# Routing weights of experts 4 to 7 of the first image pair spread through DRAM, and the closing adds moved from GpSimd to VectorE

### What is the reference?

```python
logits = xf @ gate_w + gate_b
probs = softmax(logits)
top2_vals, top2_idx = top_k(probs, 2)
cw = zeros((N, E)).at[arange(N)[:, None], top2_idx].add(top2_vals)   # routing weights
...
for w1, bb1, w2, bb2, we in experts:      # 8 of them
    h = gelu(xf @ w1 + bb1)
    acc = acc + we[:, None] * (h @ w2 + bb2)
```

### What was edited?

Only experts 0 to 3 of the first stream are still spread by TensorE and ScalarE (`PICKED = 4`). Experts 4 to 7 of it take the way through DRAM too, so there are now two writes of rows and five reads (2 and 2 layers, then 2, 2 and 4), each for both images of its pair. On TensorE, `hidden(12)` moves ahead of `second(4)`. GpSimd does 11 of the 16 steps' adds; VectorE does the last five adds, between its last steps and after them.

```diff
-CW_ON_ACT = {0: 7, 1: 7, 2: 9, 3: 9}
-CHUNKS = (2, 2, 4)
-ON_POOL = 12
+CW_ON_ACT = {0: 7, 1: 7}
+PICKED = 4
+CHUNKS = ((0, 4, 2), (0, 6, 2), (1, 0, 2), (1, 2, 2), (1, 4, 4))
+ON_POOL = 11
...
@@ sync
-            sp.wait_ge(S["cwT_ok"], 2)
-            sp.dma_start(scratch[:, :, :].rearrange("i e n -> (i e) n"), cwR[:, :]).then_inc(S["rows_out"], 16)
-            sp.wait_ge(S["rows_out"], 16)
-            at = 0
-            for c, count in enumerate(CHUNKS):
-                for i in range(PAIR):
-                    sp.dma_start(CW[rows_of(i), 1, at:at + count, :]...,
-                                 scratch[i, at:at + count, :]....broadcast_to(
-                                     [C, count * N])).then_inc(S[f"cw_spread{c}"], 16)
-                at += count
+            for j in range(STREAMS):
+                rows = scratch[j].shape[1]
+                sp.wait_ge(S[f"rows{j}_ok"], 1)
+                sp.dma_start(scratch[j][:, :, :].rearrange("i e n -> (i e) n"), cwR[0:PAIR * rows, j, :]).then_inc(
+                    S[f"rows{j}_out"], 16)
+                sp.wait_ge(S[f"rows{j}_out"], 16)
+                for c, (stream, at, count) in enumerate(CHUNKS):
+                    if stream == j:
+                        row = at + rows - E
+                        sp.dma_start(CW[:, j, at:at + count, :].rearrange("p e n -> p (e n)"),
+                                     scratch[j][:, row:row + count, :].rearrange("i e n -> i (e n)").unsqueeze(1).broadcast_to(
+                                         [PAIR, C, count * N])).then_inc(S[f"cw_spread{c}"], 16)
...
@@ gpsimd
-            pool.wait_ge(S["t_ok"], ON_POOL + 2)
-            nc.gpsimd.tensor_tensor(SUM[:, ON_POOL, :], T[:, ON_POOL, :], T[:, ON_POOL + 1, :], ALU.add)
...
@@ vector, shares(0) and by_expert
-                nc.vector.tensor_copy(parts[:, :, 0, :], cw[:, j, :, :]).then_inc(S["cwh_ok"], 1)
+                nc.vector.tensor_copy(parts[:, :, 0, :], cw[:, j, :, 0:PICKED]).then_inc(S["cwh_ok"], 1)
+                nc.vector.tensor_copy(parts[:, :, 2, :].bitcast(F32), cw[:, j, :, PICKED:E]).then_inc(S["cwl_ok"], 1)
...
-                to = (cwT, cwR)[j]
-                nc.vector.tensor_copy(to[:, :], CB[TURNED[j] % 2][0:(CR, PAIR * E)[j], 0:N]).then_inc(S["cwT_ok"], 1)
+                if j == 0:
+                    nc.vector.tensor_copy(cwT[:, :], CB[TURNED[j] % 2][0:CR, 0:N]).then_inc(S["cwT_ok"], 1)
+                rows = (CR, PAIR * E)[j]
+                nc.vector.tensor_copy(cwR[0:rows, j, :], CB[TURNED[j] % 2][0:rows, 0:N]).then_inc(S[f"rows{j}_ok"], 1)
...
@@ vector, the steps
+                if n == 13:
+                    dve.wait_ge(S["t_ok"], 13)
+                    nc.vector.tensor_tensor(SUM[:, 11, :], T[:, 11, :], T[:, 12, :], ALU.add).then_inc(S["tail_ok"], 1)
+                if n == 14:
+                    dve.wait_ge(S["t_ok"], 15)
+                    nc.vector.tensor_tensor(SUM[:, 12, :], T[:, 13, :], T[:, 14, :], ALU.add).then_inc(S["tail_ok"], 1)
+                    dve.wait_ge(S["tail_ok"], 2)
+                    nc.vector.tensor_tensor(SUM[:, 13, :], SUM[:, 11, :], SUM[:, 12, :], ALU.add).then_inc(S["tail_ok"], 1)
+            dve.wait_ge(S["tail_ok"], 3)
+            dve.wait_ge(S["t_ok"], 16)
+            nc.vector.tensor_tensor(SUM[:, 14, :], SUM[:, 13, :], T[:, 15, :], ALU.add).then_inc(S["tail_ok"], 1)
+            dve.wait_ge(S["tail_ok"], 4)
             dve.wait_ge(S["sum1_ok"], ON_POOL - E)
-            dve.wait_ge(S["pair_ok"], 1)
-            ... SUM[:, n - 2, :] = SUM[:, ON_POOL - 1, :] + SUM[:, ON_POOL, :]     (most_ok)
-            ... SUM[:, n - 1, :] = T[:, n - 1, :] + T[:, n, :]                     (last_ok)
-            ... SUM[:, n, :] = SUM[:, n - 2, :] + SUM[:, n - 1, :]                 (sum1_ok)
+            nc.vector.tensor_tensor(SUM[:, 15, :], SUM[:, 14, :], SUM[:, ON_POOL - 1, :], ALU.add).then_inc(S["sum1_ok"], 1)
...
@@ tensor
-            each(weights, 2, 3)
-            hidden(10)
-            each(second, 4, 5, 6, 7)
-            hidden(12)
-            each(second, 8, 9)
+            each(hidden, 10, 12)
+            each(second, 4, 5, 6, 7, 8, 9)
             hidden(14)
             each(second, 10, 11, 12, 13, 14, 15)
```

More of the change, by code:

```diff
@@ L87, in build @@
         later = sb("later", [P, E, E])
-        CR = PAIR * 2 * E
-        pick = sb("pick", [CR, E, PAIR, C], F32R)
+        CR = PAIR * (2 * PICKED + E - PICKED)
+        pick = sb("pick", [CR, PICKED, PAIR, C], F32R)
         inv_a = sb("inv_a", [P, 3 * QK + 3])
@@ L151, in build @@
         cwT = sb("cwT", [CR, N], F32R)
-        cwR = sb("cwR", [PAIR * E, N])
-        scratch = nc.dram_tensor("cw_rows", (PAIR, E, N), F32)
+        cwR = sb("cwR", [CR, STREAMS, N])
+        scratch = [nc.dram_tensor("cw_rows0", (PAIR, CR // PAIR, N), F32), nc.dram_tensor("cw_rows1", (PAIR, E, N), F32)]
         XC = sb("XC", [P, N])
@@ L174, in build @@
         prc_mm pru_mm sq20_ok xc1_ok sq21_ok var2_mm ln2_ok r2_ok tn_ok lg_mm lmax_ok lg_ok half_tanh below_ok above_ok ex_ok esum_ok rsum_ok prob_ok
-        diff0_ok diff1_ok beats_ok rank_ok cw_ok cwh_ok cwl_ok cwT_mm cwT_ok rows_out h_mm g_ok cwb_mm cw_act y_mm t_ok xr_ok sum0_ok sum1_ok pair_ok most_ok last_ok""".split()
+        diff0_ok diff1_ok beats_ok rank_ok cw_ok cwh_ok cwl_ok cwT_mm cwT_ok rows0_ok rows1_ok rows0_out rows1_out h_mm g_ok cwb_mm cw_act y_mm t_ok xr_ok sum0_ok sum1_ok tail_ok""".split()
         names += [f"cw_spread{c}" for c in range(len(CHUNKS))]
@@ L194, in build @@
         HB = [slice(0, 2), slice(4, 6), slice(2, 4)] + [slice(0, 2), slice(4, 6)] * 2 + [slice(0, 2)]
-        SPREAD = [None, 0, 1, None, 2, 3]
+        SPREAD = [None, 0, 1, None]
         TURNED = [k for k, use in enumerate(SPREAD) if use is None]
@@ L251, in _ @@
             sp.dma_start(W2[:, :, :], w2).then_inc(S["w2_in"], 16)
-            sp.wait_ge(S["cwT_ok"], 2)
-            sp.dma_start(scratch[:, :, :].rearrange("i e n -> (i e) n"), cwR[:, :]).then_inc(S["rows_out"], 16)
-            sp.wait_ge(S["rows_out"], 16)
-            at = 0
-            for c, count in enumerate(CHUNKS):
-                for i in range(PAIR):
-                    sp.dma_start(CW[rows_of(i), 1, at:at + count, :].rearrange("p e n -> p (e n)"),
-                                 scratch[i, at:at + count, :].rearrange("e n -> (e n)").unsqueeze(0).broadcast_to(
-                                     [C, count * N])).then_inc(S[f"cw_spread{c}"], 16)
-                at += count
+            for j in range(STREAMS):
[10 more added lines that the diff above has]
+                                         [PAIR, C, count * N])).then_inc(S[f"cw_spread{c}"], 16)
             for j in range(STREAMS):
@@ L280, in _ @@
             pool.wait_ge(S["centre_ok"], 1)
-            parts = ident[0:CR, 0:CR].rearrange("p (i s e) -> p s e i", i=PAIR, s=2)
-            nc.gpsimd.tensor_tensor(pick[:, :, :, :], parts[:, 0].unsqueeze(3).broadcast_to([CR, E, PAIR, C]),
-                                    parts[:, 1].unsqueeze(3).broadcast_to([CR, E, PAIR, C]),
+            parts = ident[0:CR, 0:CR].rearrange("p (i s e) -> p s e i", i=PAIR, e=PICKED)
+            nc.gpsimd.tensor_tensor(pick[:, :, :, :], parts[:, 0].unsqueeze(3).broadcast_to([CR, PICKED, PAIR, C]),
+                                    parts[:, 1].unsqueeze(3).broadcast_to([CR, PICKED, PAIR, C]),
                                     ALU.add).then_inc(S["pick_ok"], 1)
@@ L299, in _ @@
                 add(pool, nc.gpsimd, n)
-            pool.wait_ge(S["t_ok"], ON_POOL + 2)
-            nc.gpsimd.tensor_tensor(SUM[:, ON_POOL, :], T[:, ON_POOL, :], T[:, ON_POOL + 1, :], ALU.add).then_inc(
-                S["pair_ok"], 1)
         @block.scalar
@@ L655, in shares @@
                 dve.wait_ge(S["cw_ok"], j + 1)
-                parts = cws[:, :, :].rearrange("p t (i s e) -> p (t i) s e", i=PAIR, s=2)
-                nc.vector.tensor_copy(parts[:, :, 0, :], cw[:, j, :, :]).then_inc(S["cwh_ok"], 1)
+                parts = cws[:, :, :].rearrange("p t (i s e) -> p (t i) s e", i=PAIR, e=PICKED)
+                nc.vector.tensor_copy(parts[:, :, 0, :], cw[:, j, :, 0:PICKED]).then_inc(S["cwh_ok"], 1)
+                nc.vector.tensor_copy(parts[:, :, 2, :].bitcast(F32), cw[:, j, :, PICKED:E]).then_inc(S["cwl_ok"], 1)
                 dve.wait_ge(S["cwh_ok"], j + 1)
-                nc.vector.tensor_tensor(parts[:, :, 1, :], cw[:, j, :, :], parts[:, :, 0, :].bitcast(F32),
+                nc.vector.tensor_tensor(parts[:, :, 1, :], cw[:, j, :, 0:PICKED], parts[:, :, 0, :].bitcast(F32),
                                         ALU.subtract).then_inc(S["cwl_ok"], 1)
@@ L685, in _ @@
                 dve.wait_ge(S["y_mm"], n + 1 if n >= 12 else n // 2 * 2 + 2)
-                if j == 0:
+                if n < PICKED:
                     weights_out(dve, n // 2)
                 else:
-                    chunk = [c for c in range(len(CHUNKS)) if sum(CHUNKS[:c + 1]) > e][0]
```

(19 more changed lines are left out.)

### What does the profiler show before the change?

How to read it: one execution, slowest core, us unless ns; L and a number is a source line. 1 busy time by engine, 2 the same in 40 slices (tenths; PEclk the granted TensorE clock), 3 DMA queues, 4 the chain that set the end, 5 groups by cost and what they waited for, 6 DMA issues and landing times.

```text
span 50.4 us, 911 instructions
## 1 busy us (share of the span) xinstructions
PE 41.9 (83%) x282; PEld 29.2 (58%) x282; DVE 33.8 (67%) x119; ACT 31.3 (62%) x73; POOL 14.4 (29%) x26
## 2 busy tenths in 40 slices
PE   3999958989694999999999998999999999990000
PEld 1997536876393678576687683574566556640000
DVE  2709825789998996755559989985923906349820
ACT  0904499894979593599596599999388083800000
POOL 4699000000003500000000000000588788878100
PEclk9999999999999999999999999999999999999999
DMA  0497830000000000000000000000003649800002
GB/s 0 80 279 203 301 153 8 0 0 0 0 0 0 6 0 0 0 13 6 0 0 0 0 0 0 0 0 0 13 0 141 197 115 262 204 30 0 0 11 93
DMA packets 1668, 2.67 MB, mean 53 GB/s; under 512 B 240, under 2 KB 1024, under 8 KB 1664
## 3 DMA queue, kind: packets, MB, share of 16 engines
q1 hardware_dynamic: 1520, 2.50, 17.2%
q10 hardware_dynamic: 144, 0.12, 0.7%
HBM read 2.34 MB, written 0.28 MB: 52 GB/s over the span
## 4 chain that ended last, share of the span: by engine, by line
PE 36%; DVE 25%; POOL 17%; issue 6%; ACT 6%; POOLq 2%; DVEq 0%
POOL SUM L235 17%; PE banks L709 5%; PE banks L799 4%; DVE nmax L539 4%; PE banks L717 4%; PE banks L729 3%; ACT PX L360 3%; PE banks L781 2%; PE banks L816 2%; DVE Q L497 2%; PE banks L892 2%; PE banks L807 2%; PE banks L937 2%; PE banks L824 2%; DVE XR L607 2%
## 5 line engine op out<-in xcount | busy, mean ns | idle before, releaser
L407 ACT ACTIVATE G<-banks,PB 128x512 f32<-128x512 f32 x16 | 9.8, 694 | 2.7 <-PE banks L892 2.7
L691 DVE SCALAR_TENSOR_TENSOR T<-banks,PB,CW 128x256 f32<-128x256 f32 x16 | 6.8, 474 | 4.8 <-PE banks L937 2.8
L892 PE MATMUL banks<-TN,W 64*128 64x256 f32 x64 | 8.5, 396 | 0.0
L937 PE MATMUL banks<-G,W 128*64 128x256 f32 x64 | 8.0, 387 | 0.0
L235 POOL TENSOR_TENSOR SUM<-T,SUM 128x256 f32<-128x256 f32 x10 | 7.3, 729 | 1.4
L892 PEld LDWEIGHTS banks<-TN,W 64*128 64x128 f32 x64 | 5.7, 186 | 1.9 <-issue 0.7
L235 POOL TENSOR_TENSOR SUM<-T,XR 128x256 f32<-128x256 f32 x2 | 1.5, 727 | 18.6 <-DVE T L691 18.6
L937 PEld LDWEIGHTS banks<-G,W 128*64 128x64 f32 x64 | 4.1, 136 | 2.9 <-issue 1.2
L360 ACT ACTIVATE PX<-banks,nmax 128x256 f32<-128x256 f32 x8 | 3.7, 472 | 1.0 <-DVE nmax L539 1.0
L293 POOL TENSOR_TENSOR pw_bd<-pw,own 128x256 f32<-128x256 f32 x1 | 0.6, 613 | 11.0 <-DVE pwc L528 11.0
L709 PE MATMUL banks<-const-float32-0.0 128*128 128x128 f32 x14 | 3.3, 390 | 0.0
(11 more groups left out here) (138 smaller groups left out, 79.3 us busy)
## 6 DMA issues: line engine op xcount, KB each, us to landing
W<-in_w SPq DMA_DIRECT2D x1, 512.0 KB, 5.3
CW<-cw_rows SPq DMA_DIRECT2D x4, 128.0 KB, 3.4
CW<-cw_rows SPq DMA_DIRECT2D x2, 256.0 KB, 4.6
X<-in_x SPq DMA_DIRECT2D x2, 128.0 KB, 2.7
W<-in_w SPq DMA_DIRECT2D x1, 256.0 KB, 5.5
out_y<-SUM SPq DMA_DIRECT2D x2, 128.0 KB, 2.1
PA<-in_pack_a ACTq DMA_DIRECT2D x1, 118.5 KB, 2.8
PB<-in_pack_b SPq DMA_DIRECT2D x1, 118.0 KB, 3.4
```

Source lines behind the costliest of these rows:

```text
L407: nc.scalar.activation(G[:, n, :].rearrange("p (i t) -> p i t", i=PAIR), hidden_out(n), ACT.Gelu, bias=b("b1")[:, e:e + 1]).then_inc(S["g_ ...
L691: nc.vector.scalar_tensor_tensor(T[:, n, :], expert_out(n), b("b2")[:, e:e + 1], CW[:, j, e, :], ALU.add, ALU.mult).then_inc(S["t_ok"], 1)
L892: last = nc.tensor.matmul(hidden_out(m)[:, i, :], W1[rows_of(i), STEPS[m][1], :], TN[rows_of(i), j, :], start=True, stop=True)
L937: last = nc.tensor.matmul(expert_out(n)[rows_of(i), :], W2[:, e, :], G[:, n, i * N:(i + 1) * N], start=True, stop=True)
```

### How long did it take before?

| what | value |
|---|---|
| median of the runs | 51.93 us |
| the profiled execution's own time | 52.16 us |
| its span in the profile | 50.4 us |
| granted TensorE clock, mean | 0.998 |
| PE busy | 41.9 us (83%) |
| DVE (VectorE) busy | 33.8 us (67%) |
| ACT (ScalarE) busy | 31.3 us (62%) |
| POOL (GpSimd) busy | 14.4 us (29%) |
| one add of GpSimd (L235) | 729 ns, 870 ns from start to start |
| the first add of GpSimd starts, its last ends | 35.78 us, 46.85 us |
| PE busy, 33 to 45 us | 12.0 of 12.0 us |
| bytes moved by the DMA engines, 39 to 41, 41 to 43 and 43 to 45 us | 182, 209 and 127 GB/s |
| out_y store, issue to landing | 2.1 us |

### What was expected?

VectorE's step 12, waiting for the last routing weights, was to start at about 45.0 us, as before, with a longer tail of adds behind it: 51.93 + 1.1 - 0.1 = 52.9 us, range 51.7 to 54.0.

### Faster or slower?

Slower: a run takes 51.9% more time than it did.

The changed kernel takes 78.91 us (median of 4 runs, 78.45 to 79.12), the kernel before in the same job 52.06 us (4 runs, 51.74 to 52.22). The ratio is 1.519, with a 95% interval of 1.511 to 1.528.

A forecast was written before the change was run, and what follows sets the result against it.

The forecast's parts named there:

- the closing adds: VectorE's end: five adds behind step 12 instead of three, three of them waiting; 4.16 us instead of 3.08, 1.1 us longer.
- 1 MB at some 230 GB/s has landed at 44.4 to 45.6: Second stream's routing-weight reads from DRAM: three reads, released by the second write's landing, let step 12 start at about 45.0.
- step 12: VectorE's step released by the last group of routing weights; forecast to start at about 45.0 us, as before.
- Fewer issues: Reads of the second stream's routing weights: three issue in about 2.5 us instead of 4.55.
- The second write: Write of rows to DRAM: issued at about 36.8 us behind 512 KB of reads, landing at 38.3 to 39.6.
- TensorE: 0.7 us of spreading matmuls removed, but second transposes 0.6 us later: next to no gain, step 12's product at about 44.1.
- The strongest way to the other side: Early reads let step 12 start at 44.1 or 43.7 us, outweighing the tail: 51.3 us; over 1% faster given 0.11.

### Why the prediction had the sign right and the size wrong by 26 us

The forecast was 52.9 us (51.7 to 54.0), slower by about 1 us. The kernel took 78.91 us. The sign was right mostly by luck: the only term for slower was the closing adds, and they make 0.8 of the 26.8 us; the other 26 come from the routing weights, which were forecast to arrive as early as before.

**The main cause.** Each read of routing weights out of DRAM, now one for both images, has a source access pattern that begins with a dimension of 2 (the images; behind it 64 repeats and the columns), and such a DMA ran on 2 of the core's 16 DMA engines. While these reads ran alone the DMA share was 0.12 to 0.13, which is 2/16, at 35 to 52 GB/s; before the change it was 0.56 to 0.80 at 182 to 209 GB/s from 39 to 43 us. With one DMA per image put back and all else of the change kept, the kernel took 55.34 us: 23.6 of the 27 us are gone. The joint read alone, put into the kernel before, took it from 51.7 to 67.83 us. With per-image reads and only the 64 repeats written as 2 x 32 it took 80.87 us, as 4 x 16 repeats 64.61 us at a share of 0.25 to 0.26. With joint reads whose source begins with 16 it took 55.35 us. So it is neither the bytes nor the joining of two images but the size of the pattern's first dimension.

The Trainium skill states this as a rule, in "DMA: Bandwidth & Descriptors", section "Why a DMA increments its semaphore by 16 and not by 1": the slowest dimension above 1 of each of the two patterns is taken, and the transfer is spread over the largest number of engines up to 16 that divides both. The shares measured here agree: 0.12 to 0.13 for a 2, 0.25 to 0.26 for a 4, and with 64 or 16 in front 0.5 to 1.02, where 0.80 already takes more than 12 engines. The destination had 64 or 128 partitions in front in every one of these kernels and did not set the count. The same page, section "🎯 Rules for kernel authors", advises one transfer over 128 partitions in place of two over disjoint halves; that holds here only with the right pattern: one transfer gave 78.91 us, two halves 55.34 us, and one transfer with 16 in front 55.35 us, writes eight times as large included (one run).

**The step that failed** is "1 MB at some 230 GB/s has landed at 44.4 to 45.6". It assumed that a merged DMA moves its bytes like the DMAs it replaces, at a rate even above the 182 and 209 GB/s of the kernel before. In the changed kernel the megabyte took 23.8 us from first issue to step 12 instead of 8.4. Fewer issues were to save time too, 2.5 us for three reads instead of 4.55; in the changed kernel they took 3.56. With 16 in front they took 1.81, and from first issue to step 12 the three joint reads then took 6.6 us against 8.2 for six per-image ones.

**The second write.** It was forecast to be issued at about 36.8 us, behind 512 KB of reads, and to land 1.5 to 2.8 us later. It was issued at 35.26, as the two joint reads ahead of it took only 1.14 us to issue. But it took 12.03 us to land: those 512 KB sat on two engines, and the 16 KB write did not complete before them (the last of them released VectorE at 47.20, the write landed at 47.29). With per-image reads it took 3.0 us. That it must queue was seen; for how long depends on the same rate.

**What the forecast misjudged even without this.** With per-image reads the last group released step 12 at 47.84, not at about 45.0. The write was issued at 36.64, close to the forecast, but its landing at 39.66 was the latest end of the forecast's 38.3 to 39.6, and the six reads then needed 8.2 us, as per-image reads save no issue time. With joint reads whose source begins with 16, step 12 still started at 47.52. So moving experts 4 to 7 through DRAM delayed the second stream's weights by 2.7 us even with reads on all engines: that kernel was still 7% slower (55.34 against 51.7 us), and with the closing adds of before as well some 5% (54.1 us).

**The closing adds.** Forecast: 4.16 us from step 12 to the end instead of 3.08. Measured: 3.90, so 0.8 us more, not 1.1; with per-image reads and the old adds put back it was 3.07. The mechanism was right, five adds behind step 12 of which some wait for the operation before; the size was 0.3 us too large.

**TensorE** was said to gain next to nothing, since two added copies of VectorE would delay the second stream's transposes by 0.6 us. They were not late: in the changed kernel they ran at 34.26 us, before the change at 34.42. From the first transposes to the second it was 3.39 us instead of 3.15, but the first ran 0.4 us earlier (30.87 against 31.27), for a reason that is not shown. With per-image reads the last second layer ended at 44.25 instead of 45.3, so TensorE gained 1.05 us, and nobody used it: VectorE waited for routing weights.

**The strongest way to the other side**, the reads landing so early that step 12 starts at 43.7 us, never came into reach. No kernel run here started it before 47.18 with the change's order of writes and reads. The range was made of scatter in landing times, and had no case in which a DMA changes its rate.

### What carries over to other kernels?

When DMAs are merged, write out both access patterns as the instruction carries them and look at the first dimension of each: with a 2 or a 4 there the transfer got two or four engines here, though it moved 128 to 512 KB. A wait for DMA beside a DMA share of 0.13 that does not move means two busy engines out of sixteen: where the share is steady and the engines never pause, 16 times the share counts them. And a small write whose landing gates the next reads should not be issued behind large reads: here a 16 KB write behind 512 KB of reads took 3.0 us instead of 1.45 even when these reads were spread over the engines.

### What did the runs show of the hardware that was not expected?

- Two dimensions of repeats (dimensions of step 0) are not folded into one: 64 repeats and 2 x 32 repeats name the same bytes in the same order, and took 55.34 and 80.87 us.
- Fewer engines did not make the single packet slower. The median packet of 2 KB took 84 ns in each of these kernels, with a 2, a 4, a 16 or a 64 in front. One of 4 KB took 162 ns with two engines and with four, 159 to 187 in the changed kernels with 64 or 16 in front, and 269 in the kernel before. So what fell was the number of packets in flight, not the speed of each. Yet the rate is not even: with two engines it fell to 25 GB/s for a microsecond (53 to 54 us of the changed kernel) at the same share of 0.12, and why is not shown.
- With TensorE waiting for VectorE to free its banks in the changed kernel (busy 0.55 of the 4 us from 43 us on), its granted clock was 0.83 from 43 to 47 us and 0.50 (1.2 GHz) from 47 us to the end. The second layers that ran then took 2.83 us for 12 matmuls, against 2.81 us for 24 at full clock. It cost nothing here, since VectorE waited for the reads long after they were done. The stretches, with the granted clock third from the end:

```profile
43.00:47.00 4.00, 0.55 (x4) 0.10 (x4) 0.00 (x0) 0.00 (x0) 0.89 (x2) 0.83 0.12 44
...
49.00:51.00 2.00, 2.00 (x10) 0.79 (x6) 0.00 (x0) 0.00 (x0) 0.36 (x1) 0.50 0.13 51
```
